# Deformable layers with one semaphore clear and hats made on VectorE; attention with its strings in the logit banks and its row sums from a band matmul

## The diff under test

Deformable layers: the absolute value and relu of the hats become two VectorE instructions, right behind VectorE's own subtraction. Half of the first part's offset stores, and six of its eleven loads, are issued by GpSimd instead of SP. The inner stages of a layer no longer clear their semaphores nor have the barrier that goes with it; this happens once, at the layer's end.

Attention: the norm of x shares a block with the qkv product, which begins on the first normalised half, and VectorE takes the statistics of q, k and v out of PSUM beside ScalarE's copy. The sums of the relative embeddings over a sliding run of 64 are a product of a 127x64 band of ones with the embeddings spread to 128 columns. Strings go to the two logit banks instead of two banks that turn_back also uses, and are made a tile earlier.

In the diff, context lines are cut; the further classes of inner stages get the same `outer` argument.

```diff
--- before.py
+++ after.py
@@ -55,9 +55,13 @@
-    def __init__(self, nc, ctx, tag):
-        self.nc, self.ctx, self.tag, self.sems = nc, ctx, tag, []
-        ctx.callback(self.end)
+    def __init__(self, nc, ctx, tag, home=None):
+        self.nc, self.ctx, self.tag = nc, ctx, tag
+        if home is None:
+            self.sems = []
+            ctx.callback(self.end)
+        else:
+            self.sems = home.sems
@@ -132,8 +136,7 @@
             qt = st.sb("qt", [P, TILES, 8, H])
-            rel = st.sb("rel", [P, 8, 2 * H - 1])
-            attention_scales_and_core(nc, st, x, qt, rel, o_sb, rs, ins, scratch)
+            attention_scales_and_core(nc, st, x, qt, o_sb, rs, ins, scratch)
         with ExitStack() as ctx:
@@ -142,7 +145,8 @@
     gx = st.sb("gx", [P, HW])
-    instance_norm(nc, st, x[:, :], gx[:, :])
+    gstats, gmv, rstd = st.sb("gstats", [P, NCH, 6]), st.sb("gmv", [P, 2]), st.sb("grstd", [P, 1])
+    gready, groot, normed = st.sem("gready"), st.sem("groot"), st.sem("normed")
     wq, qkv = st.sb("wq", [P, 2, P]), st.sb("qkv", [P, 2, W, H])
@@ -150,7 +154,7 @@
     prep, avgd, root, rooted, stored = (st.sem(n) for n in ("prep", "avgd", "root", "rooted", "stored"))
-    affine = st.sem("affine")
+    affine, taken = st.sem("affine"), st.sem("taken")
     link = Link(st.sem("link"))
@@ -177,17 +181,23 @@
                 hf, c = divmod(k, NCH)
+                if k < NCH:
+                    pe.wait_ge(normed, c // 4 + 1)
                 if k >= 4:
                     pe.wait_ge(done, k - 3)
+                    pe.wait_ge(taken, k - 3)
                 pe.matmul(banks[:, k % 4, :], wq[:, hf, :], gx[:, c * CH:(c + 1) * CH], start=True, stop=True).then_inc(mm, 1)
...
         def _(act):
+            act.wait_ge(gready, 1)
+            act.activation(rstd[:, :], rstd[:, :], ACT.Sqrt).then_inc(groot, 1)
             for k in range(2 * NCH):
...
                 act.wait_ge(mm, k + 1)
+                act.wait_ge(taken, k + 1)
                 act.copy(qkv[:, hf, :, c * ROWS:(c + 1) * ROWS].rearrange("p w h -> p h w"),
@@ -195,11 +205,23 @@
         def _(dve):
+            for c in range(NCH):
+                last = dve.bn_stats(gstats[:, c, :], x[:, c * CH:(c + 1) * CH])
+            link(dve, last)
+            link(dve, dve.bn_aggr(gmv[:, :], gstats[:, :, :]))
+            dve.tensor_scalar(rstd[:, :], gmv[:, 1:2], EPS, None, ALU.add).then_inc(gready, 1)
+            dve.wait_ge(groot, 1)
+            link(dve, dve.reciprocal(rstd[:, :], rstd[:, :]))
+            for c in range(2):
+                part = slice(c * HW // 2, (c + 1) * HW // 2)
+                dve.tensor_scalar(gx[:, part], x[:, part], gmv[:, 0:1], rstd[:, 0:1], ALU.subtract, ALU.mult).then_inc(normed, 1)
+            for k in range(2 * NCH):
+                hf, c = divmod(k, NCH)
+                dve.wait_ge(mm, k + 1)
+                dve.bn_stats(stats[:, hf, c, :], banks[:, k % 4, :]).then_inc(taken, 1)
+            dve.wait_ge(taken, 2 * NCH)
+            dve.wait_ge(done, 2 * NCH)
             for hf in range(2):
-                dve.wait_ge(done, NCH * (hf + 1))
-                flat = qkv[:, hf, :, :].rearrange("p w h -> p (w h)")
-                for c in range(NCH):
-                    link(dve, dve.bn_stats(stats[:, hf, c, :], flat[:, c * CH:(c + 1) * CH]))
                 link(dve, dve.bn_aggr(mv[:, hf, :], stats[:, hf, :, :]))
@@ -226,18 +248,8 @@
-def attention_scales_and_core(nc, st, x, qt, rel, o_sb, rs, ins, scratch):
+def attention_scales_and_core(nc, st, x, qt, o_sb, rs, ins, scratch):
     R = 2 * H - 1
-    relf = rel[:, :, :].rearrange("p a b -> p (a b)")
-
-    def rel_ij(src, c):
-
-        return view(src, c * R + H - 1, [[1, H], [-1, H]])
-
-    def rel_ji(src, c):
-
-        return view(src, c * R + H - 1, [[-1, H], [1, H]])
-
     sums = st.sb("sums", [P, 2, 5, TILES])
@@ -251,8 +263,10 @@
     early = f0[:, :, :].rearrange("p a b -> p (a b)")
-    relsq = early[:, 0:6 * R].rearrange("p (k r) -> p k r", k=6)
-    rows = early[:, 6 * R:6 * R + 10 * H].rearrange("p (k h) -> p k h", k=10)
+    rows = early[:, 0:10 * H].rearrange("p (k h) -> p k h", k=10)
+    spread = early[0:R, 10 * H:10 * H + 10 * P].rearrange("p (k r) -> p k r", k=10)
+    relt, band, terms = st.sb("relt", [R, 4]), st.sb("band", [R, H]), st.sb("terms", [R, 10])
+    widened, summed = st.sem("widened"), st.sem("summed")
     mx = st.sb("mx", [P, H])
@@ -275,8 +289,8 @@
         def _(sp):
-            sp.dma_start(rel[:, :, :].rearrange("p a b -> p (a b)"),
-                         for_rows(ins["relative"].rearrange("(z a) b -> z (a b)", z=1), P)).then_inc(rel_loaded, 16)
+            sp.dma_start(relt[:, :], ins["relative_t"]).then_inc(rel_loaded, 16)
+            sp.dma_start(band[:, :], ins["band"]).then_inc(rel_loaded, 16)
             for img in range(B):
@@ -298,15 +312,15 @@
-            dve.wait_ge(rel_loaded, 16)
-            for side in range(2):
-                for k, (a, b) in enumerate(((0, 0), (0, 1), (1, 1))):
-                    link(dve, dve.tensor_tensor(relsq[:, side * 3 + k, :], rel[:, side * 2 + a, :], rel[:, side * 2 + b, :], ALU.mult))
-                for c in range(2):
-                    link(dve, dve.tensor_reduce(rows[:, side * 5 + c, :], rel_ij(relf, side * 2 + c), AX.X, ALU.add))
-                for k in range(3):
-                    link(dve, dve.tensor_reduce(rows[:, side * 5 + 2 + k, :],
-                                                rel_ij(relsq[:, :, :].rearrange("p a b -> p (a b)"), side * 3 + k), AX.X, ALU.add))
+            dve.wait_ge(rel_loaded, 32)
+            link(dve, dve.tensor_copy(view(terms[:, :], 0, [[5, 2], [1, 2]]), view(relt[:, :], 0, [[2, 2], [1, 2]])))
+            for k, (a, b) in enumerate(((0, 0), (0, 1), (1, 1))):
+                link(dve, dve.tensor_tensor(view(terms[:, :], 2 + k, [[5, 2]]), view(relt[:, :], a, [[2, 2]]), view(relt[:, :], b, [[2, 2]]), ALU.mult))
+            dve.tensor_copy(spread[:, :, :], view(terms[:, :], 0, [[1, 10], [0, P]])).then_inc(widened, 1)
+            for half_rows in range(2):
+                dve.wait_ge(summed, half_rows + 1)
+                link(dve, dve.tensor_copy(rows[:, 5 * half_rows:5 * half_rows + 5, :],
+                                          turn_ps[:, half_rows, 0:5 * H].rearrange("p (k h) -> p k h", h=H)))
             dve.wait_ge(tiles_loaded, 16 * 2 * TILES)
@@ -367,6 +381,12 @@
         def _(pe):
+            pe.wait_ge(rel_loaded, 32)
+            pe.wait_ge(widened, 1)
+            for k in range(10):
+                step = pe.matmul(turn_ps[:, k // 5, k % 5 * H:(k % 5 + 1) * H], spread[:, k, :], band[:, :], start=True, stop=True)
+                if k % 5 == 4:
+                    step.then_inc(summed, 1)
             pe.wait_ge(loads, 16 * 3)
@@ -422,7 +442,7 @@
                 act.wait_ge(lg_ready, 8 * t)
-                act.copy(strings[0:96, :], back_ps[0:96, :, :].rearrange("p a f -> p (a f)")).then_inc(strung_copied, 1)
+                act.copy(strings[0:96, :], lg_ps[0:96, :, :].rearrange("p a f -> p (a f)")).then_inc(strung_copied, 1)
@@ -439,10 +459,9 @@
             string(1)
+            keep_strings(1)
             exponent(0)
             for t in range(TILES):
-                if t + 1 < TILES:
-                    keep_strings(t + 1)
                 if t:
@@ -457,6 +476,8 @@
                 act.copy(sv_sb[:, :], turn_ps[:, 0, 0:64 * CG]).then_inc(sv_copied, 1)
+                if t + 2 < TILES:
+                    keep_strings(t + 2)
                 act.wait_ge(back, 2 * t + 1)
@@ -472,9 +493,9 @@
                 if t:
-                    pe.wait_ge(kept, 2 * (t - 1))
+                    pe.wait_ge(lg_used, 8 * t)
                 for e, first in enumerate(STRINGS):
-                    step = pe.transpose(back_ps[0:96, e // 4, e % 4 * P:(e % 4 + 1) * P], row[:, first:first + 96], ident[:, :])
+                    step = pe.transpose(lg_ps[0:96, e // 4, e % 4 * P:(e % 4 + 1) * P], row[:, first:first + 96], ident[:, :])
                 step.then_inc(strung, 1)
@@ -523,8 +544,8 @@
                 pe.wait_ge(rel_copied, t + 1)
-                if t + 1 < TILES:
-                    pe.wait_ge(strung_copied, t + 2)
+                if t:
+                    pe.wait_ge(kept, 2 * t)
                 for k in range(8):
@@ -538,13 +559,15 @@
             make_logits(0)
+            turn_strings(1)
             for t in range(TILES):
                 if t + 1 < TILES:
-                    turn_strings(t + 1)
                     make_logits(t + 1)
...
                 weigh_values(t)
+                if t + 2 < TILES:
+                    turn_strings(t + 2)
                 turn_back(t)
@@ -1282,7 +1305,7 @@
     with ExitStack() as ctx:
-        st = Stage(nc, ctx, outer.tag + "s")
+        st = Stage(nc, ctx, outer.tag + "s", outer)
         win = st.sb("win", [P, 2, TILES_X, P])
@@ -1301,9 +1324,10 @@
```

(62 more changed lines are left out.)

## What the kernel has to compute

```python
x = x + L0(_gn(x))    # attention along columns, 8 groups, with relative embeddings
x = x + L1(_gn(x))    # adaptive aggregation of 3x3 patches, then a small feed-forward
x = x + L2(_gn(x))    # dynamic 5x5 depthwise convolution
x = x + L3(_gn(x))    # seven deformable convolution layers
```

```python
# L0: per (image, column) b and group g, H = 64 rows, 2 query, 2 key and 4 value channels
qkv = _bn(einsum('bci,oc->boi', x, w_qkv))
qr = einsum('bgci,cij->bgij', q, q_emb) * 0.1        # q_emb, k_emb, v_emb: relative[:, i - j + H - 1]
kr = swapaxes(einsum('bgci,cij->bgij', k, k_emb), 2, 3) * 0.1
qk = einsum('bgci,bgcj->bgij', q, k)
sim = softmax(_bn([qk, qr, kr]) summed over the three)  # the statistics of _bn run over b, i and j
out = _bn([einsum('bgij,bgcj->bgci', sim, v), 0.1 * einsum('bgij,cij->bgci', sim, v_emb)])

# L3: one layer
offset = conv3x3(x, ow) + ob                          # 18 channels: dy and dx of 9 taps
y = sum over taps of weight[tap] @ bilinear(x at (h + ky - 1 + dy, w + kx - 1 + dx))
out = relu(gamma * batchnorm(y) + beta)
# wiring: L0, L1; L4; sum; L2, L3; L5; L6; sum
```

## Where the time went without the edit

| | before |
|---|---|
| median of 3 runs | 4410.71 us (4402.01 to 4411.08) |
| profiled execution, its own time | 4410.28 us |
| its span in the trace | 4408.1 us |
| PE busy | 3289.6 us (75%) |
| PE weight loads busy | 2391.6 us (54%) |
| DVE busy | 2627.3 us (60%) |
| ACT busy | 2171.5 us (49%) |
| POOL busy | 252.6 us (6%) |

### Its profile

The page is one execution under the profiler, slowest core; times in us unless marked ns, Lnnn a source line. Parts: engine busy times, 40 slices in busy tenths (PEclk is TensorE's granted clock), DMA queues, the critical chain, the costliest instruction groups (busy, mean ns, idle before and its releaser), DMA issues. The chain is left out here.

```text
span 4408.1 us, 87610 instructions
## 1 busy us (share of the span) xinstructions
PE 3289.6 (75%) x37253; PEld 2391.6 (54%) x37253; DVE 2627.3 (60%) x3451; ACT 2171.5 (49%) x3130; POOL 252.6 (6%) x457
## 2 busy tenths in 40 slices
PE   1188884402578987898789878987898789878986
PEld 0055553001235776567666756675667566756675
DVE  5989895575975554456455545554555455545554
ACT  1145454001004666566556655665566556655665
POOL 0000000001011100110011001100110011001100
PEclk7588886756789999999899989998999899989998
DMA  4000001052003311321132114211321132113211
GB/s 118 0 2 2 2 2 41 11 123 60 0 12 94 75 46 31 86 64 46 38 98 65 48 32 100 65 49 36 77 73 46 31 77 73 46 31 96 72 46 39
DMA packets 154671, 226.45 MB, mean 51 GB/s; under 512 B 124268, under 2 KB 128752, under 8 KB 137808
## 3 DMA queue, kind: packets, MB, share of 16 engines
q1 hardware_dynamic: 140816, 185.09, 16.6%
q0 software_dynamic: 13440, 35.40, 3.5%
HBM read 158.12 MB, written 24.83 MB: 42 GB/s over the span
## 5 line engine op out<-in xcount | busy, mean ns | idle before, releaser
L493 PE MATMUL a_lg_ps<-a_rmat,a_strings 96*128 96x512 f32 x256 | 166.4, 799 | 63.8 <-ACT a_strings L425 45.1
L450 ACT COPY a_pt<-a_turn_ps 128x512 f32<-128x512 f32 x128 | 69.2, 587 | 188.2 <-PE a_turn_ps L504 188.2
L1659 DVE TENSOR_TENSOR e3s_wta<-e3s_hats 128x640 f32<-128x640 f32 x204 | 153.9, 820 | 8.4 <-PE e3s_turn_ps L1460 8.4
L1659 DVE TENSOR_TENSOR e5s_wta<-e5s_hats 128x640 f32<-128x640 f32 x204 | 153.7, 821 | 8.3 <-PE e5s_turn_ps L1460 8.3
L1659 DVE TENSOR_TENSOR e6s_wta<-e6s_hats 128x640 f32<-128x640 f32 x204 | 153.8, 820 | 8.0 <-PE e6s_turn_ps L1460 8.0
L1564 ACT COPY e6s_wsel<-e6s_turn_ps 120x1024 f32<-120x1024 f32 x136 | 136.3, 1021 | 44.2 <-PE e6s_turn_ps L1460 44.1
L1659 DVE TENSOR_TENSOR e4s_wta<-e4s_hats 128x640 f32<-128x640 f32 x204 | 154.0, 821 | 6.2 <-PE e4s_turn_ps L1460 6.2
L1564 ACT COPY e3s_wsel<-e3s_turn_ps 120x1024 f32<-120x1024 f32 x136 | 136.0, 1020 | 43.7 <-PE e3s_turn_ps L1460 43.6
L1564 ACT COPY e2s_wsel<-e2s_turn_ps 120x1024 f32<-120x1024 f32 x136 | 136.2, 1021 | 43.3 <-PE e2s_turn_ps L1460 43.3
L1564 ACT COPY e1s_wsel<-e1s_turn_ps 120x1024 f32<-120x1024 f32 x136 | 135.9, 1020 | 43.8 <-PE e1s_turn_ps L1460 43.7
L1564 ACT COPY e4s_wsel<-e4s_turn_ps 120x1024 f32<-120x1024 f32 x136 | 136.1, 1021 | 43.3 <-PE e4s_turn_ps L1460 43.0
(11 more groups left out here) (650 smaller groups left out, 7978.4 us busy)
## 6 DMA issues: line engine op xcount, KB each, us to landing
b_wb<-pixel_weights_scratch SPq DMA_DIRECT2D x36, 512.0 KB, 19.8
e0s_win<-windows_scratch SPq DMA_DIRECT2D x51, 320.0 KB
e4s_win<-windows_scratch SPq DMA_DIRECT2D x51, 320.0 KB
e1s_win<-windows_scratch SPq DMA_DIRECT2D x51, 320.0 KB
e2s_win<-windows_scratch SPq DMA_DIRECT2D x51, 320.0 KB
e5s_win<-windows_scratch SPq DMA_DIRECT2D x51, 320.0 KB
e6s_win<-windows_scratch SPq DMA_DIRECT2D x51, 320.0 KB
e3s_win<-windows_scratch SPq DMA_DIRECT2D x51, 320.0 KB
```

Of the source, the lines that this page charges most:

```text
L450: act.copy(pt[:, 4 * k:4 * k + 4, :], turn_ps[:, k % 2, :].rearrange("p (m n) -> p m n", n=P)).then_inc(turned_copied, 1)
L493: pe.matmul(lg_ps[:, e % 2, :], strings[0:96, e * P:(e + 1) * P], rmat[0:96, e * CH:(e + 1) * CH], start=True, stop=True).then_inc(lg_read ...
L1659: step = dve.tensor_tensor(view(to, a * 40, [[WIN, m], [Q, WR], [1, Q]]), view(hat, 0, [[HATS, m], [1, WR], [0, Q]]), view(hat, WR + Q * a ...
```

## A guess before measuring

TensorE was taken to set the pace in the seven deformable layers. From 4410.7 us, 308 (44 a layer) and 45 in attention came off, giving 4058, put at 4070 us for new small waits; range 3985 to 4170.

## Measured

Run time went down by 6.2%.

The changed kernel took 4138.23 us (median of 4 runs, 4133.46 to 4139.85) against 4410.9 us for the kernel before in the same comparison: ratio 0.9385, 95% interval 0.9368 to 0.9401, 6.2% less. Its profiled execution has a span of 4131.7 us, 276.4 us shorter than before.

What follows compares the result with a forecast made beforehand.

Steps and rivals of the forecast that it cites:

- waits and a clock that might stay as they were: Deformable layers: the range allows half of the clock's gain and a quarter of the waits to stay, or all to go.
- The main cause: Deformable layers: ScalarE's two hat passes delay its weight copies, so TensorE stands still 1.82 us once per sweep.
- shorter stalls: Deformable layers: 26 us a layer gained of the 30.0 us that TensorE lost in 36 waits.
- the clock's term: Deformable layers: 12 us a layer gained of the granted clock's share, 0.05 of the layer, about 20 us.
- The price on VectorE: Deformable layers: hats cost VectorE 3.3 us a sweep, hidden in about 8 us of waiting in each.
- the start of a layer: First products wait 5 us behind what the loads allow; 4 us a layer gained, as GpSimd's queue may give part back.
- attention's core: VectorE starts on the logits straight after its own products; strings made earlier meet that wait, so about 5 us gained.
- Attention ahead of the core: Ten reductions of 4.42 us leave VectorE, 25 us gained; statistics beside copies and loads during the norm, 15 us.
- Fewer clears: Deformable layers: fewer semaphore clears gain 2 us a layer.
- new small waits: Whole kernel: they usually take some of the gain back, so the sum of 4058 became 4070 us.

## Afterwards

### Why the prediction came out in its range, and which of its steps missed

The forecast was 4070 us with a range of 3985 to 4170; 4138.2 us were measured, so 272.7 us were saved where about 341 had been forecast. The range had been made wide for waits and a clock that might stay as they were. These two came nearly as forecast, and the shortfall arose at two other steps, so that it stayed inside the range is partly luck.

**The main cause was right.** The gain is the removal of a burst of 3.2 us from ScalarE's queue, once in each sweep: the copies that TensorE needs stood behind it. With the two hat passes alone put back in their old place on ScalarE, the kernel took 4376.9 us, 238.7 us more than with them on VectorE. The forecast had 26 us a layer from shorter stalls and 12 us from the clock. The traces show 23.4 us (TensorE's waits for weight copies fell from 30.0 to 6.6 us in layer 6) and 13.8 us (the same 4185 matmul rows were busy 373.3 us and then 359.5). Both terms of the sum hold in size. With the hats back in their old place 10.1 of the 13.8 us returned, so most of the clock's term is of the same cause. But the forecast read the slow clock off one sweep, where after a stall of 1.82 us TensorE ran 5.2 us at a mean granted clock of 0.67 although it was busy nearly throughout. Of the 13 such stalls of layer 6, six were followed by a low clock and seven by the full one, and with the hats put back four of 13; what decides is open. The Trainium skill describes this pattern in "TensorE: Matmul & The Clock Gate", section "HAM oscillation — how this bites in real kernels": work that comes in bursts between waits begins each burst on the throttled clock. This case's trace agrees in part, with 0.61 to 0.67 behind six stalls and 1.00 ahead of them, and departs from it behind the other seven, where the clock stayed at 1.00.

**It was the place in the queue, not the amount of work.** With the hats on ScalarE, but issued right before the 4.44 us in which TensorE multiplies by the layer's weights and needs nothing copied, the kernel took 4144.9 us, the changed kernel's time within the spread. ScalarE then had 266 us of work in layer 6, as much as before the change (262). So VectorE's help was not needed for this gain.

**The price on VectorE was right in kind and a little high.** The forecast had 3.3 us a sweep, hidden in VectorE's waiting. The two instructions take 1.81 and 0.98 us for 1584 elements, 2.8 us together, and TensorE's waits for VectorE's products of the large kind in layer 6 stay at 4.1 us (4.3 before). The Trainium skill, "VectorE: DVE Perf Modes", section "The perf-mode tier table (the rule you actually need)", states that in float32 an operation of one tensor and a scalar runs at twice the rate of one that reads two tensors; the trace agrees, with 0.62 ns an element for the first and 1.14 ns for the form that reads two.

**The step that missed most: the start of a layer.** The forecast gave it 4 us a layer of gain, since the first products stood 5 us behind what the loads allow, and named GpSimd's queue as a risk. In fact TensorE's wait there grew from 5.5 to 7.6 us. Splitting the offset loads freed SP early, SP issued the six window loads of 320 KB, and GpSimd's small loads of 4 to 12 KB landed up to 11.1 us after their issue; VectorE's first subtraction came 29.8 us after the first convolution instead of 22.2. With the window loads held back until GpSimd's had landed, the longest landing was 2.2 us and the kernel took 4111.2 us; with all loads on SP it took 4103.3 us, 34.9 us less than the changed kernel. So a slow queue of GpSimd, which the forecast feared, was not it. Small transfers met bulk ones that had been let go in the middle of them. Without the split the forecast gain was there: the first products of layer 6 came 26.5 us after the first convolution (34.7 with the split, 33.2 before the change), and the layer took 398.9 us instead of 404.1. The Trainium skill says in "DMA: Bandwidth & Descriptors", section "Issuing engines are not separate DMA queues", that transfers run on the same 16 DMA engines and interleave whoever issued them; by that statement the split could save only issue time. These runs agree: with the window loads held back, the split brought the first subtraction forward by 1.2 us (20.4 us after the first convolution, 21.6 with all loads on SP).

**A second step missed by its sign: attention's core.** The forecast had 5 us of gain from strings that are ready earlier, because they meet VectorE's own work. It cost time: with the strings' old place alone put back the kernel took 4127.7 us, 10.5 us less, and the core 523.9 us instead of 537.2. VectorE is the engine that paces the core (busy 448 of 537 us), and there are only two banks of logits. TensorE fills both early and then stands still until VectorE has read one; behind that VectorE waited 57.8 us for logits instead of 42.3. The forecast had seen that the early strings meet a wait, but not that a longer wait of TensorE ahead of its six remaining banks costs VectorE time. The lower clock does not explain it by itself: over the whole core the mean granted clock was 0.84 with the old place and 0.82 in the changed kernel, but 0.82 also in the kernel before, whose core took 529.0 us. What lies between TensorE's wait and VectorE's stays open.

**Attention ahead of the core was right**, as far as the two traces show; no run put its parts back one at a time. The forecast had 15 us for statistics and loads beside other work, and 25 us for the ten reductions, of which the rest is hidden behind the tiles' loads. The store of q, k and v starts at 40.9 instead of 55.6 us (14.8 us), and the core at 134.3 instead of 173.5 (39.2 us in all, so 24.4 us more).

**Fewer clears** were given 2 us a layer, 14 in all, which was too much: with the clears put back the kernel took 4140.3 us, 2 us more and inside the spread, and at most 4148.8.

**The sum.** The forecast's steps come to 353 us, 12 of which it took off for new small waits; the spans of the two traces differ by 276.4 us. Of the 76.6 us between them, 13 are attention's core and 63 are the layers, 9 in each: about 6 at its start, 1.2 from clears (20.3 us between layers became 19.5, where 2 us had been counted), 0.8 from stalls and clock (37.2 instead of 38), and 1 that is not assigned.

### What to carry to other kernels

Look in the timeline for what stands ahead of the instruction that the pacing engine waits for: a long instruction in an in-order queue costs what it delays, and the cure may be a move of a few lines within the same engine, into a stretch where nobody waits for it, rather than to another engine. Count a stall of TensorE with what may follow it: here 23.4 us of waits a layer came with 13.8 us of lower clock, though the clock fell behind fewer than half of the stalls, so one sweep is too few to read it from. Before spreading small, urgent loads over two issuers, see what the first issuer sends next, and hold bulk transfers back until the small ones have landed; and making an operand ready earlier need not help where the consumer's banks, not the operand, are what limits: here it made the core 13.3 us longer.

### What the runs showed of the hardware that was not expected

A gap of TensorE of 1.82 us in otherwise dense work was followed by 5.2 us at a mean granted clock of 0.67 in some sweeps and at 1.00 in others of the same layer. Loads of 4 to 12 KB took up to 11.1 us to land when six loads of 320 KB from another issuer were issued in the middle of them, and 1.9 to 2.2 us when those were held back. Each issue on GpSimd took about 0.57 us, against 0.3 us on SP.
